# Layer 1's gathers in two rounds: four lists of seven groups from a partly filled table, then the rest

### Which function is being tuned?

```python
def _L1_gnn_ref(h, adj, W, a):
    Wh = h @ W
    a1, a2 = (a[:F_OUT, 0], a[F_OUT:, 0])
    e = (Wh @ a1)[:, None] + (Wh @ a2)[None, :]
    e = leaky_relu(e, 0.2)
    scores = where(adj > 0, e, NEG_INF)
    attention = softmax(scores, axis=1)
    return elu(attention @ Wh)

h = maximum(_layernorm(x), 0.0)
x = x + _L0_gnn_ref(h, entity_embs, adj, W0, a0)   # attention over entity_embs, added to h, elu
h = maximum(_layernorm(x), 0.0)
x = x + _L1_gnn_ref(h, adj, W1, a1)
```

### What was edited?

The table's first piece (six groups) signals a semaphore of its own. GpSimd waits for it alone and gathers the first four lists of groups 0 to 6; it then waits for the second piece and gathers what is left: five lists of groups 0 to 6, nine of group 7. The last two groups' part of table 1 is filled early with rows of V[0]. Four small Vector operations find the largest index in the lists gathered ahead; if it is 3072 or more, the flag sends the graph to the general path. Vector's masking of a group in layer 1 waits for both of its parts.

```diff
+AHEAD = 6
+AHEAD_GROUPS = GROUPS - 1
...
-        TABLE_PIECES = [(0, GROUPS - 2), (GROUPS - 2, GROUPS)]
+        TABLE_PIECES = [(0, AHEAD), (AHEAD, GROUPS)]
...
             for n, (q0, q1) in enumerate(TABLE_PIECES):
                 sp.wait_ge(v1_scaled, n + 1)
-                sp.dma_start(tab_v[1][:, q0 * GT:q1 * GT, :], V[1][:, q0 * GT:q1 * GT, :]).then_inc(tab_out, 16)
+                if n == 1:
+                    sp.wait_ge(tab_filled, 16)
+                sp.dma_start(tab_v[1][:, q0 * GT:q1 * GT, :], V[1][:, q0 * GT:q1 * GT, :]).then_inc(tab_ahead if n == 0 else tab_out, 16)
...
-        def gather(L, q, rows):
-            for c in range(LISTS):
+        def gather(L, q, rows, first=0, last=LISTS, sems=None):
+            for c in range(first, last):
                 nc.gpsimd.indirect_dma_start(
                     out=rows[:, c, :], out_offset=None, in_=tab[L][:, :],
                     in_offset=bass.IndirectOffsetOnAxis(ap=idx_all[:, q * LISTS + c:q * LISTS + c + 1], axis=0),
-                ).then_inc(rows_in[L][q % 2], 16)
+                ).then_inc((sems or rows_in[L])[q % 2], 16)
...
-            pool.wait_ge(tab_out, 16 * (1 + len(TABLE_PIECES)))
+            pool.wait_ge(tab_filled, 16)
+            pool.wait_ge(tab_ahead, 16)
+            for q in range(AHEAD_GROUPS):
+                if q >= 2:
+
+                    pool.wait_ge(rows_ahead[q % 2], (q // 2) * GT * 16)
+                gather(1, q, rows1(q), 0, GT, rows_ahead)
+            pool.wait_ge(tab_out, 32)
             for q in range(GROUPS):
                 if q >= 2:
 
-                    pool.wait_ge(rows_in[1][q % 2], (q // 2) * LISTS * 16)
-                gather(1, q, rows1(q))
+                    pool.wait_ge(rows_in[1][q % 2], (q // 2) * (LISTS - GT) * 16)
+                gather(1, q, rows1(q), GT if q < AHEAD_GROUPS else 0)
...
             act.dma_start(tab_v[0], V[0][:, :, :]).then_inc(tab_out, 16)
+            act.dma_start(tab_v[1][:, AHEAD * GT:, :], V[0][:, AHEAD * GT:, :]).then_inc(tab_filled, 16)
...
-            dve.wait_ge(rows_in[L][k], (q - k + 2) * (LISTS * 8))
+            if L == 0:
+                dve.wait_ge(rows_in[0][k], (q - k + 2) * (LISTS * 8))
+            elif isinstance(q, int) and q >= AHEAD_GROUPS:
+                dve.wait_ge(rows_in[1][k], (q - k) * ((LISTS - GT) * 8) + LISTS * 16)
+            else:
+                dve.wait_ge(rows_ahead[k], (q - k + 2) * (GT * 8))
+                dve.wait_ge(rows_in[1][k], (q - k + 2) * ((LISTS - GT) * 8))
...
-            nc.vector.tensor_copy(over[:, 1:2], over[:, 0:1]).then_inc(over_ready, 1)
+            link = linker(dve, link_ahead)
+            ahead = idx_all[:, :].rearrange("p (q c) -> p q c", c=LISTS)[:, 0:AHEAD_GROUPS, 0:GT]
+            link(nc.vector.reduce_max(far[:, :], ahead, X))
+            link(nc.vector.reduce_max(over[:, 2:3], far[:, :], X))
+            link(nc.vector.tensor_scalar(over[:, 2:3], over[:, 2:3], float(AHEAD * GT * P), 2.0 * VALID,
+                                         ALU.is_ge, ALU.mult))
+            nc.vector.tensor_tensor(over[:, 1:2], over[:, 0:1], over[:, 2:3], ALU.max).then_inc(over_ready, 1)
```

More of the change, by code:

```diff
@@ L116, in graph_attention @@
         over = sb("over", [P, 4])
+        far = sb("far", [P, AHEAD_GROUPS])
         kept = sb("kept", [P, KCOLS])
@@ L236, in graph_attention @@
         rows_in = [[sem(f"rows_in{L}{k}") for k in range(2)] for L in range(2)]
+        rows_ahead = [sem(f"rows_ahead{k}") for k in range(2)]
+        tab_ahead = sem("tab_ahead")
+        tab_filled = sem("tab_filled")
         def pair(name):
@@ L248, in graph_attention @@
         link_end = sem("link_end")
+        link_ahead = sem("link_ahead")
         link_root = sem("link_root")
```

### Where does the old version spend its time?

The page is one execution under the profiler, slowest core; times in us unless marked ns, Lnnn a source line. Parts: engine busy times, 40 slices in busy tenths (PEclk is TensorE's granted clock), DMA queues, the critical chain, the costliest instruction groups (busy, mean ns, idle before and its releaser), DMA issues.

```text
span 500.7 us, 6733 instructions
## 1 busy us (share of the span) xinstructions
PE 271.5 (54%) x2174; PEld 236.4 (47%) x2174; DVE 352.7 (70%) x837; ACT 188.1 (38%) x481; POOL 221.6 (44%) x175
## 2 busy tenths in 40 slices
PE   1016263333473793762973935677412288778881
PEld 1014252332372673652862824666301177677871
DVE  1356799897999988999989968646631455666652
ACT  0142741013344424452452463465300154455540
POOL 0300041888359068087086282700037777777000
PEclk9999999997595566675575765666555556667565
DMA  6999999969187476475730010100511111222010
GB/s 145 337 425 425 415 351 295 400 219 354 54 320 328 147 289 263 175 289 232 249 103 8 3 22 0 23 3 0 65 34 26 25 27 26 38 35 36 15 33 13
DMA packets 24417, 78.19 MB, mean 156 GB/s; under 512 B 15810, under 2 KB 17858, under 8 KB 20292
## 3 DMA queue, kind: packets, MB, share of 16 engines
q1 hardware_dynamic: 11444, 70.83, 38.1%
q0 software_dynamic: 4608, 4.88, 5.7%
q10 hardware_dynamic: 8336, 2.13, 2.1%
HBM read 74.61 MB, written 3.21 MB: 155 GB/s over the span
## 4 chain that ended last, share of the span: by engine, by line
DVE 32%; PE 22%; issue 15%; POOL 14%; ACT 6%; DMA 5%; SPq 4%; DVEq 0%; POOLq 0%; ACTq 0%
POOL A L383 14%; PE sums L460 6%; DVE edges L945 5%; PE kbank L521 4%; DVE slots L955 4%; DMA A<-in_adj_dram 3%; PE work L452 3%; DVE Mx L845 3%; PE work L443 3%; SPq L352 3%; ACT keys L676 2%; DVE top L963 2%; DVE keyi L1017 2%; DVE over L970 2%; PE kbank L518 1%
## 5 line engine op out<-in xcount | busy, mean ns | idle before, releaser
L383 POOL DMA_INDIRECT A<-value_table,idx_all x81 | 81.9, 1011 | 78.6 <-DMA value_table<-V 44.5
L945 DVE TENSOR_SCALAR edges<-A 128x4096 bf16<-128x4096 int32 x32 | 73.1, 2291 | 16.8 <-DMA A<-in_adj_dram 15.8
L383 POOL DMA_INDIRECT Vga<-value_table,idx_all x36 | 48.0, 1333 | 61.5 <-DVE idx_all L1025 38.1
L634 ACT ACTIVATE weights<-scores,nguard 128x384 f32<-128x384 f32 x64 | 34.2, 604 | 93.1 <-DVE nguard L825 93.1
L443 PE MATMUL work<-cst,wT 128*128 128x128 f32 x192 | 40.6, 394 | 28.6 <-DVE wT L836 16.5
L487 PE MATMUL low<-code_w,edges 128*128 128x10 bf16 x1024 | 31.3, 168 | 43.9 <-DVE edges L945 43.8
L383 POOL DMA_INDIRECT Vgb<-value_table,idx_all x27 | 36.9, 1366 | 39.5 <-PE sums L460 30.9
L460 PE MATMUL sums<-A,PT 128*128 128x66 f32 (+1 forms) x216 | 45.3, 403 | 15.4 <-ACT PT L641 15.4
L487 PEld LDWEIGHTS low<-code_w,edges 128*128 128x128 bf16 x1024 | 31.8, 103 | 45.1 <-DVE edges L945 44.9
L460 PEld LDWEIGHTS sums<-A,PT 128*128 128x128 f32 x216 | 43.7, 312 | 17.9 <-issue 16.2
L443 PEld LDWEIGHTS work<-cst,wT 128*128 128x128 f32 x192 | 36.8, 215 | 30.0 <-DVE wT L836 17.0
(11 more groups left out here) (161 smaller groups left out, 593.8 us busy)
## 6 DMA issues: line engine op xcount, KB each, us to landing
A<-in_adj_dram SPq DMA_DIRECT2D x32, 2048.0 KB, 10.9
A<-value_table,idx_all POOLq DMA_INDIRECT x81, 2.5
value_table<-V ACTq DMA_DIRECT2D x1, 1056.0 KB, 62.7
out_dram<-out_tiles ACTq DMA_DIRECT2D x8, 128.0 KB, 2.1
value_table<-V SPq DMA_DIRECT2D x1, 792.0 KB, 10.1
Vga<-value_table,idx_all POOLq DMA_INDIRECT x36, 6.2
cst<-const_tables_dram SPq DMA_DIRECT2D x1, 483.0 KB
Vgb<-value_table,idx_all POOLq DMA_INDIRECT x27
```

What stands on the lines that cost most here:

```text
L383: nc.gpsimd.indirect_dma_start(out=rows[:, c, :], out_offset=None, in_=tab[L][:, :], in_offset=bass.IndirectOffsetOnAxis(ap=idx_all[:, q * ...
L634: nc.scalar.activation(weights[:, t, :], scores[:, t, :], ACT.Exp, bias=nguard[:, t:t + 1], scale=SLOPE).then_inc(exps_done[L], 1)
L945: nc.vector.tensor_scalar(edges[:, k % 2, :], A[:, k, :], 0.0, None, ALU.is_gt).then_inc(edges_ready, 1)
```

### How fast was the old version?

| | us |
|---|---|
| median of 3 runs | 495.36 |
| lowest, highest | 494.89, 499.38 |
| span of the profiled execution | 500.7 |
| TensorE busy (matmul) | 271.5 (54%) |
| VectorE busy | 352.7 (70%) |
| GpSimd busy | 221.6 (44%) |
| ScalarE busy | 188.1 (38%) |
| share of the chain of waits on the gathers of line 383 | 14% |

### What was predicted before the run?

The prediction took layer 1's end to be set by when the first groups' rows are whole, more than by the last gather; +18.8 - 1 + 0.5 = +18.3 us on 495.4 gave 514.0 us, range 508.5 to 519.5.

### What happened to the run time?

New time over old: 1.0692, so slower.

| | us |
|---|---|
| before, median of 4 runs | 497.37 (494.89 to 499.97) |
| after, median of 4 runs | 532.34 (529.22 to 534.38) |
| after over before | 1.0692, 95% interval 1.0614 to 1.0770 |
| span of the profiled execution, before and after | 500.7 and 530.9 |

The change makes the kernel 35 us slower. The forecast was 514.0 (508.5 to 519.5): the direction came, about twice the size. A run over 1.5% above the fastest of its kernel counts as slow, and all ratios and intervals leave such runs out, while the medians hold all runs.

The account below looks back on a forecast made before the run.

Parts of the forecast that it names:

- The early fill: Layer 0: 264 KB more written early, together with the four small Vector operations, cost some 0.5 us.
- The order of the gathers: Layer 1: group 1 whole after 38 gathers, not 18, so first value matmuls start +18.8 us later, near 424.4.
- the earlier start: Layer 1: gathers start when the first table piece lands, near 363.1 instead of 369.31, 6.2 us gained.
- The loop that "cannot catch up": Layer 1: arithmetic stays at about 11.7 us a group though rows come every 6.25; shorter waits may return 1 us.
- The strongest way to the other side: Layer 1: higher TensorE clock, loop under 8 us, last gather binds, end 6 us sooner, 489; faster by over 1%: 0.04.
- The sum: Whole kernel: +18.8 - 1 + 0.5 = +18.3 us, on 495.4.

### Why the kernel became slower, and where the prediction went wrong

Two causes add up, and both are shown by runs. The larger is one instruction in layer 0, the issue of the early fill of table 1's last part, which held ScalarE for 36.3 us and made the kernel some 23 us longer. The smaller, some 12 us, is the order of the gathers in layer 1.

**The early fill: forecast about 0.5 us with the four small Vector operations, measured 20 to 26 us. This is the step that failed.** The prediction costed the fill by its 264 KB and did not ask what its issue would do to the engine that issues it. ScalarE issued it right behind the 1,056 KB write of table 0, which the trace of before shows as small packets (4,112 on that queue in the first 120 us, 264 bytes each), and while SyncE's adjacency loads kept the DMA engines full. The issue held ScalarE for 36.3 us, from 23.55 to 59.90. ScalarE empties TensorE's code banks in layer 0, so the pipeline behind it stopped: from 20 to 85 us TensorE was busy 11.5 us instead of 25.4 and Vector 25.3 instead of 49.2, and the first keys came 26.4 us late. With the fill added alone to the kernel before, the time was 518.82 us against 495.62, ratio 1.0494 (1.0396 to 1.0593). With the change whole but the fill issued in layer 0's fourth step it was 505.16, and with the two issues swapped it was 507.72, both against 532.34 for the change as it stands. By the ratios to the kernel before (1.0692 for the change, 1.0494 for the fill alone, 1.0158 and 1.0291 for the other two) the place of the issue costs 24, 26 and 20 us. The bytes and packets moved elsewhere cost nothing that shows; the place of the issue does. The four Vector operations were not run alone; they are also in the kernel with two groups ahead, which is faster than before. The Trainium skill's page "DMA: Bandwidth & Descriptors", section "Issuing engines are not separate DMA queues", calls the time on the sequencer to initiate a DMA usually small beside the DMA itself; the 0.40 us of table 0's issue, beside the 44.9 us until it landed, agree, and the 36.3 us of the next one, beside 47.0, do not.

The trace of before had the same pattern in SyncE's queue. Its timeline from 5 us: the entity table's load (line 350) and the load of x (line 354), both made of runs of 64 floats, each with an adjacency tile (line 352) behind it:

```profile
5.81 0.80 SPq L350 DMA_DIRECT2D V<-n_L_gnn_entity_embs_dram  x1
6.65 4.16 SPq L352 DMA_DIRECT2D A<-in_adj_dram  x1
11.01 0.71 SPq L354 DMA_DIRECT2D xs<-in_x_dram  x1
11.76 9.54 SPq L352 DMA_DIRECT2D A<-in_adj_dram  x3
```

The tile's issue behind the entity table takes 4.16 us, and the three behind x take 9.54 us together, 8.59 of them the first, while the load of x, behind a tile, takes 0.71. That is a row from which the cost of a second issue could have been forecast. SyncE has nothing else to do; ScalarE has.

**The order of the gathers: forecast +18.8 us at the first value matmuls, measured +19.7; this step was right.** The forecast let the 20 gathers that now come before group 1 is whole cost 25.0 us, less 6.2 for the earlier start. From the issue of the table's second piece to the first value matmuls it took 40.6 us before and 60.3 after (382.9 to 443.2), and 58.6 both with the fill issued late and with the issues swapped. Group 0 is whole only after 33 gathers instead of 9 and group 1 after 38 instead of 18. The first gather starts 1.0 us before the second piece is issued instead of 4.3 after it, 5.3 us gained, and that does not pay for it (25.0 - 5.3 = 19.7). The start that the forecast gave, 363.1, is 0.3 above the sum of its two terms, 352.67 and 10.1, which changes nothing. With only two groups gathered ahead the same stretch took 33.1 us and the kernel 484.57 us, ratio 0.9810 (0.9729 to 0.9892): the early start gains time there, and seven groups ahead spoil it.

**The loop that "cannot catch up": forecast 1 us given back, measured about 6 to 7.6. This term was mis-sized.** The prediction took the period of the arithmetic, about 11.7 us, as fixed. The eight value matmuls are 78.9 us apart from first to last before (405.62 to 484.49) and 71.4 us after (443.23 to 514.67), and 71.2 with the two issues swapped. The granted clock is 0.62 over the loop before and 0.68 after and with the swap. The windows, from the first value matmul to the end of the last, are the loop before, after, with the fill issued late, with the fill alone, and with two groups ahead:

```profile
405.60:489.80 84.20, 69.88 (x348) 66.44 (x348) 52.84 (x89) 39.56 (x80) 44.85 (x44) 0.62 0.17 30
```

```profile
443.20:520.00 76.80, 63.87 (x348) 60.80 (x348) 51.08 (x87) 39.54 (x80) 25.18 (x24) 0.68 0.14 24
```

```profile
415.80:494.10 78.30, 65.93 (x348) 64.12 (x348) 50.95 (x87) 39.55 (x80) 24.01 (x24) 0.65 0.12 23
```

```profile
425.60:510.40 84.80, 68.97 (x348) 65.05 (x348) 52.74 (x89) 39.60 (x80) 45.08 (x44) 0.64 0.15 29
```

```profile
392.40:475.80 83.40, 63.79 (x348) 58.69 (x348) 52.88 (x89) 39.56 (x80) 43.99 (x44) 0.70 0.16 30
```

(The columns are the stretch, its length, busy us of PE, weight loads, DVE, ACT and POOL, granted clock, DMA share, GB/s.) With two groups ahead the clock was 0.70, yet the loop took 83.4 us, since its rows come at the gathers' pace; with the fill alone it took 84.8 at 0.64. With seven groups ahead it took 76.8 and 78.3, and 76.6 with the swap. So the rows have to be there first, and a higher clock (0.68 against 0.65) then goes with a shorter loop. After the change rows are there, Vector's waits before its masking being about 1 us a group from group 2 on, and a period with fast value matmuls (3.03 us, at 466.29) is over in 9.48 us; before, Vector waited 3.0 to 6.1 us for rows in every period, and the period that began with short value matmuls (4.21 us, at 429.46) still took 12.77 us. The masking of groups 3 to 5, before and after:

```profile
418.12 1.23 DVE L834 TENSOR_TENSOR wT<-pen,A 128x1024 f32 x1 [5.00 <-DMA A<-value_table,idx_all]
430.84 1.23 DVE L834 TENSOR_TENSOR wT<-pen,A 128x1024 f32 x1 [4.57 <-DMA A<-value_table,idx_all]
441.88 1.22 DVE L834 TENSOR_TENSOR wT<-pen,A 128x1024 f32 x1 [3.04 <-DMA A<-value_table,idx_all]
```

```profile
451.66 1.23 DVE L857 TENSOR_TENSOR wT<-pen,A 128x1024 f32 x1 [0.92 <-PE work L459]
462.84 1.23 DVE L857 TENSOR_TENSOR wT<-pen,A 128x1024 f32 x1 [0.87 <-DMA A<-value_table,idx_all]
472.33 1.23 DVE L857 TENSOR_TENSOR wT<-pen,A 128x1024 f32 x1 [0.93 <-PE work L459]
```

**The strongest way to the other side**, a higher clock and an end 6 us sooner, was half there: the clock rose, but the late start outweighed it.

**The sum.** Layer 1 came to +12.3 us (19.7 late, 7.5 given back) where +17.8 was forecast, and the stall to about 23 (518.82 against 495.62) where 0.5 was forecast: 12.3 + 23 is about 35, the measured difference. (The cut through the two profiles shows 18 for the stall, as the profiled execution of before reached the second piece late: at 364.98, against 359.3 and 359.4 in the two kernels whose fill held nobody.) Had the fill been free, the time would have been between 505 and 512 (an estimate: 497.37 times 1.0158 and 1.0291), around the lower end of the stated range. So the direction was no luck: the order of the gathers alone makes the kernel slower, by 1.6% and 2.9% in the two kernels without the stall. The forecast had two errors of opposite sign, and the one it did not see was the larger.

What stays open: what exactly releases ScalarE at 59.90. The traces show this much. While the adjacency loads ran, ScalarE's queue moved 144 packets in 5 us (50 to 55 us). SyncE could issue no more loads once Vector, out of work, freed no more of their buffers; the loads ended at about 56.4, the queue then moved 1,792 packets in 3.5 us, and ScalarE was released. At the release 2,631 of the queue's 5,152 packets had moved since 20 us, and 2,696 in the kernel with the fill alone (released at 59.4). So the hold lasted as long as the queue crawled beside the loads, and the loads ended because the hold had stopped the pipeline that feeds on them; that a count of packets releases it is likely from the two near numbers and not shown.

One explanation is that the issue waits while descriptors of the DMA in front are still being made. It fits the swap, where 1,040 packets in front cost nothing, but no run shows it. The hold is that of one queue: three of SyncE's issues, between 30.5 and 40.9 us, took 0.33 to 0.35 us each while ScalarE was held. No run varied the size in front by steps, so it is not measured at which size the hold sets in. Open as well is how the lateness travels through layer 0: against the kernel with the issues swapped, the first gather of the changed kernel is 16 us late (102.0 against 86.3), the last one of the same buffer 26 (316.5 against 290.4), and the second table piece 23.5.

### What carries over to other kernels?

A DMA costs its bytes and also its issue: behind the 1,056 KB of small packets in the same queue it held a compute engine for 36 us, so look at what stands in front of an issue. Putting the small one first, or issuing it later, took the hold away here; issuing it from an engine that has time was not run. When gathers are started early, spend the early time on the groups that are used first: work for later groups, put in front, delayed the first use by 18 to 20 us and shortened the loop by 6 to 8. When two parties run at nearly the same pace, as the gathers and the arithmetic did here, a period read from a trace does not say which sets it: look at the waits in it, and ask what it becomes when one party stops limiting.

### What did the runs show of the hardware?

- One issue of a 264 KB write (1,040 packets) from ScalarE took 36.32 and 36.37 us behind a 1,056 KB write of 4,112 packets, and 0.40 us ahead of it; the 1,056 KB write behind the 264 KB one took 0.60 us. The Trainium skill's page "Perfetto Trace Analysis", section "DMA Instruction — HWDGE (DVE, Sync)", says that the profiled window of such an instruction covers the wait for the descriptor generator's lock, its use, and the sequencer's semaphore push, but not the movement of the data, and that the movement may start before all descriptors are made, particularly when there are more than the descriptor buffer holds. The traces agree that the window is not the transfer: the fill's issue takes 36.3 us in one order and 0.40 in the other, for the same bytes.
- Beside the adjacency loads ScalarE's queue moved 660 packets from 20 to 50 us before and 659 after, so the hold itself did not speed it up. By 59.9 us it was 946 and 2,631: the loads had run out of free buffers (SyncE's longest wait for Vector is 24.0 us), and table 0 was in HBM 44.9 us after its issue instead of 62.7.
- The granted clock in layer 1 lay between 0.62 and 0.70 over the loop, by the execution, and the value matmuls of one group took between 2.89 and 5.39 us with it.
